# Row maxima of an attention kernel taken one iteration and twelve units ahead, in place of two iterations

## The chip, the cores and the metric

The kernel runs on one core of a Trainium2 chip. The metric is the device time of one execution in microseconds (us); the time before is the median of three runs.

The engines that matter here are TensorE (PE: matmuls; PEld is its weight load), VectorE (DVE), ScalarE (ACT), GpSimd (POOL), and SyncE (SP), which issues nearly all DMAs.

## The reference

Two layers, each a cross-attention and a mixture of experts, on 2048 tokens of 256 channels with a context of 1601 tokens. Only the attention is touched by the change:

```python
x = x + L0_xattn(layernorm(x), ctx, positions)   # rope, 16 heads of 16
x = x + L0_ffn(layernorm(x))                     # 8 experts, top 2
x = x + L1_xattn(layernorm(x), ctx)              # 16 heads of 16, no rope
x = x + L1_ffn(layernorm(x))                     # shared and routed experts

# both attentions:
scores = einsum('bhqd,bhkd->bhqk', q, k) / 4
out = einsum('bhqk,bhkd->bhqd', softmax(scores, -1), v) @ Wo
```

Softmax needs, for each query and head, the maximum of its scores (or something near it) before the exponentials.

## The kernel before

**Tiling.** One attention layer is 16 iterations (NIT): 4 blocks of 512 queries times 4 groups of 4 heads. An iteration goes through 13 blocks j of up to 128 keys (KT). For each j and each of the 4 heads of the group, PE computes a score tile of 128 keys by 512 queries (`scores`, L754), ACT takes its exponential (L1055), and one block later PE weighs the values with it (`weigh`, L724), which accumulates in PSUM bank 3. A score tile already contains minus the row maximum: two of the rows of the stacked queries QST hold it, and two rows of ones in KSTK multiply it.

**The maxima** are computed ahead, from the same products in the other orientation: a *unit* is two matmuls of 128 queries by 400 keys for an even and an odd head (`row_piece`, L698, banks 4 to 7) and one reduction of DVE over both (L1486). 32 units make the maxima of an iteration; a last reduction joins them into M16 (`row_maxima`, L1502). Then PE transposes M16 (the *T* piece, L691), DVE negates it into NMF (L1490), POOL splits it in two parts (`cut_maxima`, L1264 and L1266), and SP copies these with four DMAs into QST (`load_nm`, L478). PE waits for the last of them (`nm_loaded`) ahead of the first score of the iteration.

**Two iterations ahead.** While the scores of iteration it run, PE and DVE do the 32 units of it+2; the T piece for it+1 stands after the first four of them, since M16 for it+1 was complete at the end of the iteration before. Nothing can be ahead of the first two iterations, so a layer begins with a *head*: 16 wide pieces (four matmuls each, L713; one reduction over 128 by 1608 elements, L1512) for iteration 0, its transpose (L797), and 16 more for iteration 1. Iterations 14 and 15 have no units left; iteration 14 has only the T piece for 15. Both take their score tiles through six PSUM banks (TAIL_BANKS), where the others have three (0 to 2), since the units use the rest.

**Order.** Every engine runs its instructions in the order in which they are written. On PE this is `piece_order`, a string for each j: s is a score, M the next piece of the maxima, V a weighing. In the loop iterations it is "sMsMssVM" for even j and "ssMsVsM" for odd j: 33 places for 32 units and T. In iterations 14 and 15 it is "ssssV". A unit's matmuls wait until DVE has taken the unit two before it (`row_taken`).

**Normalization** of the iteration before runs beside it: ACT copies the sums (L1063), SP moves them (`move_sums`, L486), DVE inverts them after the 17th piece (`shares`, L1497), SP stores and broadcasts the inverses (`move_shares`, L491 and L496), POOL multiplies (`scale_sums`). In layer 0 SP also clears a part of a table in DRAM in each iteration (`clear_rows`, L469).

## Time and profile before

| what | us |
|---|---|
| median of 3 runs | 2172.5 (2169.53 to 2178.7) |
| the profiled execution, its own time | 2171.49 |
| its span, first to last instruction | 2169.7 |
| attention of layer 0, from its first wide piece to its last copy of sums | 634.8 |
| the same in layer 1 | 619.3 |
| PE busy in the span | 1824.2 (84%) |
| DVE busy in the span | 1572.2 (72%) |
| ACT busy in the span | 1185.0 (55%) |

The attention takes more than half of the span. The busy shares are means over stages: in the head PE and DVE work by turns, in the loop PE, DVE and ACT are all near full, in the last two iterations DVE has nothing to do. What a change of one stage is worth has to be read from the instructions in order of time in that stage.

### The profile page before, as it was taken

Reading aid. Unit: us, or ns where it says so; the run is one execution under the profiler, and the core shown is the slowest. Engines: PE = TensorE matmul, PEld = TensorE weight load, DVE = VectorE, ACT = ScalarE, POOL = GpSimd, SP = SyncE. Lnnn points to the kernel's source line nnn. Section 1 sums busy time; section 2 is a strip of 40 time slices with the busy share of each in tenths; the row PEclk is TensorE's granted clock in tenths of the full one; section 3 lists DMA queues with packets and bytes.
Section 4 is the critical chain, followed back from the end, with each engine's and each line's share of the span. In section 5 each row is a group of like instructions: output and inputs, shape, how many; then the busy total and the mean of one; then the engine's idle time right before and its main releaser. Section 6 shows DMA issues by size and latency. Waiting matters only on the chain.

```text
span 2169.7 us, 34747 instructions
## 1 busy us (share of the span) xinstructions
PE 1824.2 (84%) x11740; PEld 1082.6 (50%) x11740; DVE 1572.2 (72%) x2230; ACT 1185.0 (55%) x2209; POOL 486.5 (22%) x431
## 2 busy tenths in 40 slices
PE   6669888888888889997988888888885999788880
PEld 3244333333333378885633333333323999787780
DVE  8468888888886165555988888888835565788882
ACT  4103777777778733222067777777794212444540
POOL 0330011101110125542101011101113033545545
PEclk9856999999999989998599999999998899999995
DMA  6680111111110080001100000000015014111114
GB/s 170 178 151 8 26 26 27 26 27 27 26 28 7 23 114 20 19 0 54 54 16 14 19 14 19 14 19 14 12 34 176 7 37 168 35 48 44 48 34 121
DMA packets 83891, 103.38 MB, mean 48 GB/s; under 512 B 23034, under 2 KB 60802, under 8 KB 83650
## 3 DMA queue, kind: packets, MB, share of 16 engines
q1 hardware_dynamic: 80706, 93.47, 17.7%
q0 software_dynamic: 3072, 8.39, 1.2%
q8 instruction: 72, 1.18, 0.2%
q14 instruction: 41, 0.34, 0.1%
HBM read 70.93 MB, written 33.57 MB: 48 GB/s over the span
## 4 chain that ended last, share of the span: by engine, by line
PE 53%; DVE 17%; issue 16%; POOL 6%; ACT 4%; DMA 2%; SPq 1%; POOLq 0%; DVEq 0%; ACTq 0%
PE ps L724 17%; PE ps L754 12%; PE ps L698 9%; DVE MXC L1486 8%; PE ps L852 4%; PE ps L853 4%; PE ps L854 4%; ACT PR L1055 4%; DVE VHH L1705 3%; POOL HL L1330 3%; DVE M L1512 2%; PE ps L713 2%; DMA KSTK<-k_parts 1%; DVE VHF L1700 1%; POOL YG L1379 1%
## 5 line engine op out<-in xcount | busy, mean ns | idle before, releaser
L1055 ACT ACTIVATE PR<-ps 128x512 f32<-128x512 f32 (+1 forms) x1664 | 873.6, 621 | 352.7 <-PE ps L754 351.4
L1486 DVE TENSOR_REDUCE MXC<-ps 128x2 f32<-128x800 f32 (+1 forms) x896 | 840.1, 988 | 131.5 <-PE ps L698 129.5
L698 PE MATMUL ps<-KSTK,QST 62*128 62x400 f32 (+1 forms) x1792 | 386.9, 403 | 112.7 <-DVE MXC L1486 112.7
L754 PE MATMUL ps<-QST,KSTK 64*128 64x512 f32 (+1 forms) x1664 | 470.5, 417 | 6.1 <-DVE M L1512 3.9
L724 PE MATMUL ps<-PR,VG 128*32 128x512 f32 (+1 forms) x3328 | 445.6, 608 | 13.1 <-ACT PR L1055 11.3
L698 PEld LDWEIGHTS ps<-KSTK,QST 62*128 62x128 f32 x1792 | 189.7, 186 | 374.6 <-DVE MXC L1486 353.1
L754 PEld LDWEIGHTS ps<-QST,KSTK 64*128 64x128 f32 (+1 forms) x1664 | 215.1, 183 | 215.1 <-ACT PR L1055 191.5
L852 PE MATMUL ps<-VXH,VWH 128*128 128x256 f32 x624 | 177.8, 285 | 9.3 <-DVE VHF L1700 5.1
L853 PE MATMUL ps<-VXL,VWH 128*128 128x256 f32 x624 | 178.5, 286 | 0.0
L854 PE MATMUL ps<-VXH,VWL 128*128 128x256 f32 x624 | 178.1, 285 | 0.0
L1366 POOL TENSOR_TENSOR VWL<-RES,VWH 128x768 fp32r<-128x768 f32 x69 | 134.7, 1980 | 161.0 <-ACT VWH L1153 161.0
L1120 ACT ACTIVATE SG<-ps 128x256 f32<-128x256 f32 x156 | 60.0, 385 | 162.3 <-PE ps L854 148.8
L724 PEld LDWEIGHTS ps<-PR,VG 128*32 128x32 f32 (+1 forms) x3328 | 65.8, 108 | 147.6 <-ACT PR L1055 79.8
L1512 DVE TENSOR_REDUCE M<-ps 128x1 f32<-128x1608 f32 x64 | 114.3, 1828 | 21.7 <-PE ps L713 20.1
L852 PE MATMUL ps<-VWH,VHH 128*128 128x256 f32 x312 | 95.3, 306 | 40.1 <-DVE VHL L1707 37.0
L713 PE MATMUL ps<-KSTK,QST 62*128 62x402 f32 x256 | 105.8, 565 | 26.0 <-issue 13.7
L852 PEld LDWEIGHTS ps<-VXH,VWH 128*128 128x128 f32 x624 | 120.4, 193 | 9.8 <-DVE VHF L1700 5.3
L1255 POOL COPY VG<-V 128x768 f32<-128x768 f32 x64 | 31.9, 528 | 390.9 <-PE ps L724 390.6
L854 PEld LDWEIGHTS ps<-VXH,VWL 128*128 128x128 f32 x624 | 119.4, 191 | 0.0
L853 PEld LDWEIGHTS ps<-VXL,VWH 128*128 128x128 f32 x624 | 119.1, 191 | 0.0
L1100 ACT ACTIVATE HF<-ps,BIN 128x512 f32<-128x512 f32 x64 | 44.1, 689 | 136.6 <-PE ps L854 121.1
L1700 DVE TENSOR_TENSOR VHF<-SG,ps 128x256 f32<-128x256 f32 x156 | 65.1, 417 | 61.0 <-ACT SG L1120 60.4
(182 smaller groups left out, 2472.2 us busy)
## 6 DMA issues: line engine op xcount, KB each, us to landing
QST<-q_parts SPq DMA_DIRECT2D x192, 64.0 KB
RES<-in_w SPq DMA_DIRECT2D x24, 512.0 KB, 10.0
q_parts<-PARTS SPq DMA_DIRECT2D x16, 512.0 KB, 3.8
k_parts<-PARTS SPq DMA_DIRECT2D x16, 401.0 KB, 3.4
x_by_slot<-in_zeros SPq DMA_DIRECT2D x16, 368.0 KB, 7.4
XROWS<-x_by_slot SPq DMA_DIRECT2D x23, 256.0 KB, 2.7
y_by_slot<-YROWS SPq DMA_DIRECT2D x23, 256.0 KB, 2.1
KSTK<-k_parts SPq DMA_DIRECT2D x6, 800.5 KB
```

What stands on the lines that cost most here:

```text
L698: last = nc.tensor.matmul(ps[:, bank + odd_head, 0:w], QST[row:row + NROWS, kq * (HG // 2) + h, 128 * qt:128 * qt + 128], KSTK[row:row + N ...
L713: last = nc.tensor.matmul(ps[:, wide_banks(e) + ch, 0:WIDE], QST[row:row + NROWS, kq * (HG // 2) + h, 128 * qt:128 * qt + 128], KSTK[row:r ...
L724: last = nc.tensor.matmul(ps[32 * h:32 * h + 32, ACC, :], VG[u][0:rows, j, h, :], PR[p_slot(u, j, h // 2)][0:rows, h % 2, :], start=(j == ...
L754: nc.tensor.matmul(ps[0:KROWS[j], score_bank(tail, c), :], KSTK[row:row + NROWS + 2, head, 128 * j:128 * j + KROWS[j]], QST[row:row + NROW ...
L852: nc.tensor.matmul(dst, lh, rh, start=first, stop=False)
L853: nc.tensor.matmul(dst, lh, rl, start=False, stop=False)
L854: return nc.tensor.matmul(dst, ll, rh, start=False, stop=final)
L1055: nc.scalar.activation(PR[p_slot(u, j, h // 2)][0:rows, h % 2, :], ps[0:rows, score_bank(tail, HG * j + h), :], ACT.Exp, scale=DH ** -0.5) ...
L1366: nc.gpsimd.tensor_tensor(VWL[u][:, cols], RES[:, bass.ds(e, 1), cols].rearrange("p a b -> p (a b)"), VWH[u][:, cols].bitcast(f32), ALU.su ...
L1486: nc.vector.reduce_max(MXC[:, :, pair, ch], ps[:, bank:bank + 2, 0:MAXCOLS[ch][1]], AX.X).then_inc(row_taken, 1)
L1512: nc.vector.tensor_reduce(M16[:, pair:pair + 1], ps[:, wide_banks(e):wide_banks(e) + 4, 0:WIDE], AX.XY, ALU.max).then_inc(row_taken, 1)
L1700: nc.vector.tensor_tensor(VHF[c % 2][:, :], SG[c % 2][:, :], ps[:, c, VT:2 * VT], ALU.mult).then_inc(vhf_ready, 1)
```

## The change

The maxima now run one iteration and 12 units (LEAD) ahead. The head does the 16 wide pieces of iteration 0, its transpose, and then 12 ordinary units of iteration 1 in place of 16 wide pieces. Iteration it does the remaining 20 units of it+1, joins them, then the first 12 units of it+2; the T piece for it+1 comes after four of these, as the 25th of the 33 places and no longer the 5th. Iteration 14 has the last 20 units of iteration 15, at two per j, then T at j = 10; it takes its scores through three banks, as the loop does. Iteration 15 alone uses the six banks. The rest of the chain is moved to fit: DVE inverts the sums after the 9th piece, SP moves the shares ahead of the four DMAs of the maxima, and POOL scales the sums ahead of cutting the maxima.

```diff
+        UNITS_OF_ONE, LEAD, T_BEHIND = NPAIR // 2 * len(MAXCOLS), 12, 4
         def row_pieces(kind):
+            rest = [("M", c) for c in range(LEAD, UNITS_OF_ONE)]
             if kind == "loop":
-                pairs = NPAIR // 2 * len(MAXCOLS)
-                return [("M", c) for c in range(4)] + [("T", 0)] + [("M", c) for c in range(4, pairs)]
-            return [("T", 0)] if kind == "last but one" else []
-        ROWS_HEAD = NPAIR + 1 + NPAIR
+                return (rest + [("M", c) for c in range(T_BEHIND)] + [("T", 0)]
+                        + [("M", c) for c in range(T_BEHIND, LEAD)])
+            return rest + [("T", 0)] if kind == "last but one" else []
+        OF_NEXT = UNITS_OF_ONE - LEAD
+        ROWS_HEAD = NPAIR + 1 + LEAD
...
         def piece_order(kind, j):
-            if kind != "loop":
+            if kind == "last":
                 return "ssssV"
+            if kind == "last but one":
+                return "ssMsVsM" if j < OF_NEXT // 2 else "ssssVM" if j == OF_NEXT // 2 else "ssssV"
             return "sMsMssVM" if j % 2 == 0 else "ssMsVsM"
...
# SP, in each iteration
                         move_sums(l, n - 4, v)
+                        move_shares(l, n - 4, v)
                         load_nm(l, n - 2, (n - 2) % 4)
-                        move_shares(l, n - 4, v)
                         if l == 0:
                             clear_rows(n)
...
# PE, the head of a layer, after the wide pieces and the transpose of iteration 0
+                pe.wait_ge(q_loaded, 96 * (l * (NIT - 1) + 2) + PAD_LOADS * (l + 1))
+                for c in range(LEAD):
+                    row_piece(first + NPAIR + 1 + c, row_bank(0, c), "M", c, 1)
...
-                iteration(l, NIT - 2, 0, 2, 0, "last but one", first, 0)
-                iteration(l, NIT - 1, 1, 3, 0, "last", first + 1, 1)
+                iteration(l, NIT - 2, 0, 2, "last but one", first)
+                iteration(l, NIT - 1, 1, 3, "last", l * ROWS_LAYER + ROWS_LAYER, 0)
...
# POOL
                 def of_iteration(it, u, g):
+                    if it > 0:
+                        pool.wait_ge(pv_done, two + l * PV_LAYER + KT * it)
                     stage_v(l, it + 1, 1 - u, g)
+                    if it > 0:
+                        scale_sums(l, it - 1, 1 - u, (it - 1) // 2)
+                    cut_maxima(l, it + 1, first + ROWS_LOOP * it + (T_AT if it < NIT - 2 else OF_NEXT))
...
# DVE
+                    for k, (what, c) in enumerate(row_pieces(kind)):
+                        if k == OF_NEXT:
+                            row_maxima(first + ROWS_LOOP * it + k - 1)
...
-                        if k == 16 and with_shares:
+                        if k == 8 and with_shares:
                             shares(l, it - 1)
-                    row_maxima(first + ROWS_LOOP * it + ROWS_LOOP - 1)
```

What moves is seen on three places of two engines. A row is one instruction, or several alike with their count.

DVE, head of layer 0 and iteration 0, before (M from ps is a wide reduction, MXC a unit's, M from MXC joins the units, NMF is the negated maxima):

```order
L1512 TENSOR_REDUCE M_126<-ps 128x1 x16
L1515 MEMSET scrap 1x1
L1490 TENSOR_SCALAR NMF<-ps 16x128
L1512 TENSOR_REDUCE M_126<-ps 128x1 x16
L1515 MEMSET scrap 1x1
L1486 TENSOR_REDUCE MXC<-ps 128x2 x4
L1490 TENSOR_SCALAR NMF<-ps 16x128
L1486 TENSOR_REDUCE MXC<-ps 128x2 x28
```

The same place after the change:

```order
L1506 TENSOR_REDUCE M_126<-ps 128x1 x16
L1509 MEMSET scrap 1x1
L1487 TENSOR_SCALAR NMF<-ps 16x128
L1483 TENSOR_REDUCE MXC<-ps 128x2 x32
L1499 TENSOR_REDUCE M_126<-MXC 128x16
L1483 TENSOR_REDUCE MXC<-ps 128x2 x4
L1487 TENSOR_SCALAR NMF<-ps 16x128
L1483 TENSOR_REDUCE MXC<-ps 128x2 x8
```

The second 16 wide reductions are gone; 12 of the 32 unit reductions that now follow NMF belong to the head, 20 to iteration 0, and the second NMF has moved from after 4 units of the iteration to after 24.

DVE, iterations 13 to 15 of layer 0, before (R from S inverts the sums):

```order
L1486 TENSOR_REDUCE MXC<-ps 128x2 x4
L1490 TENSOR_SCALAR NMF<-ps 16x128
L1486 TENSOR_REDUCE MXC<-ps 128x2 x12
L1497 RECIPROCAL R_121<-S_120 128x16
L1486 TENSOR_REDUCE MXC<-ps 128x2 x16
L1502 TENSOR_REDUCE M_126<-MXC 128x16
L1490 TENSOR_SCALAR NMF<-ps 16x128
L1497 RECIPROCAL R_121<-S_120 128x16 x3
```

The same place after the change, from the inversion in iteration 13 on:

```order
L1494 RECIPROCAL R_121<-S_120 128x16
L1483 TENSOR_REDUCE MXC<-ps 128x2 x11
L1499 TENSOR_REDUCE M_126<-MXC 128x16
L1483 TENSOR_REDUCE MXC<-ps 128x2 x4
L1487 TENSOR_SCALAR NMF<-ps 16x128
L1483 TENSOR_REDUCE MXC<-ps 128x2 x17
L1494 RECIPROCAL R_121<-S_120 128x16
L1483 TENSOR_REDUCE MXC<-ps 128x2 x11
L1499 TENSOR_REDUCE M_126<-MXC 128x16
L1487 TENSOR_SCALAR NMF<-ps 16x128
L1494 RECIPROCAL R_121<-S_120 128x16 x2
```

Iteration 14 had one NMF and an inversion; now it has 20 unit reductions, the join and the NMF behind them.

PE, end of iteration 13 and start of 14 in layer 0, before (ps from QST,KSTK is a score, from PR,VG a weighing, from KSTK,QST a unit, from ident the T piece):

```order
L698 MATMUL ps<-KSTK,QST 128x402 x2
L754 MATMUL ps<-QST,KSTK 128x512 x4
L724 MATMUL ps<-PR_113,VG_73 32x512 x2
L724 MATMUL ps<-PR_114,VG_73 32x512 x2
L691 MATMUL ps<-ident,M_126 16x128
L754 MATMUL ps<-QST,KSTK 128x512 x4
```

PE, end of iteration 14 and start of 15 after the change:

```order
L703 MATMUL ps<-KSTK,QST 128x402 x2
L757 MATMUL ps<-QST,KSTK 128x512 x4
L729 MATMUL ps<-PR_113,VG_73 32x512 x2
L729 MATMUL ps<-PR_114,VG_73 32x512 x2
L696 MATMUL ps<-ident,M_126 16x128
L757 MATMUL ps<-QST,KSTK 128x512 x4
L729 MATMUL ps<-PR_111,VG_73 32x512 x2
L729 MATMUL ps<-PR_112,VG_73 32x512 x2
L757 MATMUL ps<-QST,KSTK 65x512 x4
L729 MATMUL ps<-PR_113,VG_73 32x512 x2
L729 MATMUL ps<-PR_114,VG_73 32x512 x2
L757 MATMUL ps<-QST,KSTK 128x512 x4
```

The last T piece stood in the first block of iteration 14, twelve blocks ahead of the scores that need it; now two blocks (the second of 65 keys) stand between it and the first scores of iteration 15, the last row.

## Rows read from the trace of the kernel before

**Rows 1.** Windows: us, busy us of each engine (instructions), granted clock, DMA share

```profile
core 0: us, PE busy (x) PEld busy (x) DVE busy (x) ACT busy (x) POOL busy (x), PEclk, DMA share, GB/s
156.30:187.10 30.80, 26.87 (x64) 18.65 (x65) 28.59 (x16) 0.00 (x0) 0.00 (x0) 0.50 0.00 0
187.10:222.00 34.90, 32.23 (x196) 13.57 (x196) 26.51 (x30) 25.03 (x47) 0.90 (x2) 0.85 0.04 13
297.60:333.00 35.40, 31.21 (x219) 11.96 (x218) 30.31 (x35) 28.00 (x53) 3.17 (x5) 1.00 0.13 28
693.00:718.50 25.50, 22.49 (x156) 6.00 (x156) 1.22 (x4) 24.91 (x52) 4.42 (x6) 1.00 0.03 8
```

**Rows 2.** Timeline (start, us, engine, line, what, count [idle before]): heads, layer 0 and 1

```profile
187.10 0.79 PE L754 MATMUL ps<-QST,KSTK 64*128 64x512 f32 x1 [1.93 <-DVE M L1512]
...
1058.28 3.04 PE L713 MATMUL ps<-KSTK,QST 62*128 62x402 f32 x8
1059.74 2.85 SPq L478 DMA_DIRECT2D QST<-NM  x4
1060.02 28.98 DVE L1512 TENSOR_REDUCE M<-ps 128x1 f32<-128x1608 f32 x16 [1.35 <-PE ps L713]
1089.05 0.79 PE L754 MATMUL ps<-QST,KSTK 64*128 64x512 f32 x1 [1.93 <-DVE M L1512]
```

**Rows 3.** Timeline: units in iteration 0 of layer 0, at the lower clock

```profile
188.34 3.69 DVE L1486 TENSOR_REDUCE MXC<-ps 128x2 f32<-128x800 f32 x4 [1.18 <-PE ps L698]
189.39 0.70 PE L698 MATMUL ps<-KSTK,QST 62*128 62x400 f32 x2
```

**Rows 4.** Timeline: steady loop of layer 0, from j = 9 to the next iteration

```profile
322.97 1.07 PE L724 MATMUL ps<-PR,VG 128*32 128x512 f32 x8
325.73 0.45 PE L698 MATMUL ps<-KSTK,QST 62*128 62x400 f32 x2 [0.67 <-DVE MXC L1486]
326.35 1.06 PE L724 MATMUL ps<-PR,VG 128*32 128x512 f32 x8
328.37 1.06 PE L724 MATMUL ps<-PR,VG 128*32 128x512 f32 x8
333.16 0.39 PE L754 MATMUL ps<-QST,KSTK 64*128 64x512 f32 x1
```

**Rows 5.** Timeline: the chain of the maxima in the same loop

```profile
338.72 0.28 PE L691 MATMUL ps<-ident,M 128*16 128x128 f32 x1
339.92 0.44 POOL L1266 TENSOR_TENSOR NM<-NMF,NM 16x128 fp32r<-16x128 f32 x1
340.55 3.16 SPq L478 DMA_DIRECT2D QST<-NM  x4
```

**Rows 6.** Timeline: iterations 14 and 15 of layer 0

```profile
692.26 0.40 PE L754 MATMUL ps<-QST,KSTK 64*128 64x512 f32 x1
704.38 16.77 ACT L1055 ACTIVATE PR<-ps 128x512 f32<-128x512 f32 x34
718.55 0.73 PE L754 MATMUL ps<-QST,KSTK 64*128 64x512 f32 x4
```

**Rows 7.** DMA issues of SP: count, KB each, median us from issue to landing

```profile
x_by_slot<-in_zeros SPq DMA_DIRECT2D x16, 368.0 KB, 7.4
...
S<-U SPq DMA_DIRECT2D x128, 2.0 KB, 1.7
```

**Rows 8.** Timeline: T pieces of iterations 0, 1 and 13 of layer 0

```profile
193.93 0.39 PE L691 MATMUL ps<-ident,M 128*16 128x128 f32 x1
231.04 0.28 PE L691 MATMUL ps<-ident,M 128*16 128x128 f32 x1
662.00 0.28 PE L691 MATMUL ps<-ident,M 128*16 128x128 f32 x1
```

**Rows 9.** Timeline: moving the sums in the same loop, and the eighth and ninth units

```profile
337.40 2.49 SPq L486 DMA_DIRECT2D S<-U  x4
342.01 1.89 DVE L1486 TENSOR_REDUCE MXC<-ps 128x2 f32<-128x800 f32 x2 [0.48 <-PE ps L698]
```

More of the change, by code:

```diff
@@ L342, in build @@
                  "k1": (16, False, SC, kd[1]), "q1": (24, False, QB, qd[1])}
+        UNITS_OF_ONE, LEAD, T_BEHIND = NPAIR // 2 * len(MAXCOLS), 12, 4
         def row_pieces(kind):
+            rest = [("M", c) for c in range(LEAD, UNITS_OF_ONE)]
             if kind == "loop":
[L350 to L354 removed]
+                return (rest + [("M", c) for c in range(T_BEHIND)] + [("T", 0)]
[3 more added lines that the diff above has]
+        ROWS_HEAD = NPAIR + 1 + LEAD
         ROWS_LOOP = len(row_pieces("loop"))
         T_AT = row_pieces("loop").index(("T", 0))
[L357 removed]
+        ROWS_LAYER = ROWS_HEAD + (NIT - 2) * ROWS_LOOP + len(row_pieces("last but one"))
         HEADS = HG * KT
@@ L534, in attention @@
                     move_sums(l, n - 4, n % 2)
+                    move_shares(l, n - 4, n % 2)
                     load_nm(l, n - 2, (n - 2) % 4)
[L536 removed]
                     if l == 1:
@@ L727, in weigh, with iteration @@
                 last.then_inc(pv_done, 1)
-            def iteration(l, it, u, g, g2, kind, first, tail=None, follows=True):
+            def iteration(l, it, u, g, kind, first, tail=None, follows=True):
                 pieces = row_pieces(kind)
@@ L741, in rows @@
                         pe.wait_ge(q_loaded, 96 * (l * (NIT - 1) + it + 2) + PAD_LOADS * (l + 1))
-                    if tail is not None:
-                        pe.wait_ge(row_taken, two + first + k)
-                    row_piece(first + k, row_bank(u, k) if tail is None else TAIL_ROWS, what, c, g2)
+                    row_piece(first + k, row_bank(u, k), what, c, (g + (1 if k < OF_NEXT else 2)) % NG)
                     at[0] = k + 1
@@ L776, in iteration @@
                             weigh(l, step - 1, j - 1, u)
-                    if kind != "loop":
-                        rows(j)
-                while at[0] < len(pieces):
-                    rows(KT)
+                assert at[0] == len(pieces)
             def attention(l):
@@ L1072, in iteration @@
                             copy_sums(l, it - 1)
-                for it in range(NIT - 2):
+                for it in range(NIT - 1):
                     iteration(it, it % 2)
-                iteration(NIT - 2, 0, 0)
-                iteration(NIT - 1, 1, 1)
+                iteration(NIT - 1, 1, 0)
                 copy_sums(l, NIT - 1)
@@ L1505, in attention @@
                 first = l * ROWS_LAYER
-                def wide_maxima(n):
-                    for pair in range(NPAIR):
-                        e = (NPAIR + 1) * n + pair
-                        dve.wait_ge(row_ready, first + e + 1)
-                        nc.vector.tensor_reduce(M16[:, pair:pair + 1], ps[:, wide_banks(e):wide_banks(e) + 4, 0:WIDE],
-                                                AX.XY, ALU.max).then_inc(row_taken, 1)
-                    dve.wait_ge(row_taken, two + first + (NPAIR + 1) * n + NPAIR)
-                    nc.vector.memset(scrap[:, 28:29], 0.0).then_inc(m16_ready, 1)
@@ L1517, in attention @@
-                wide_maxima(0)
-                row_piece(l, -1, first + NPAIR, wide_banks(NPAIR), "T", 0)
-                wide_maxima(1)
-                def iteration(it, u, with_shares=True):
-                    for k, (what, c) in enumerate(row_pieces("loop")):
-                        if k == 0:
-                            dve.wait_ge(m16_ready, l * NIT + it + 2)
+                for pair in range(NPAIR):
+                    dve.wait_ge(row_ready, first + pair + 1)
+                    nc.vector.tensor_reduce(M16[:, pair:pair + 1], ps[:, wide_banks(pair):wide_banks(pair) + 4, 0:WIDE],
+                                            AX.XY, ALU.max).then_inc(row_taken, 1)
@@ new lines, in attention, with iteration @@
+                dve.wait_ge(row_taken, two + first + NPAIR)
+                nc.vector.memset(scrap[:, 28:29], 0.0).then_inc(m16_ready, 1)
+                row_piece(l, -1, first + NPAIR, wide_banks(NPAIR), "T", 0)
+                for c in range(LEAD):
+                    row_piece(l, 0, first + NPAIR + 1 + c, row_bank(0, c), "M", c)
+                def iteration(it, u, kind="loop", with_shares=True):
+                    for k, (what, c) in enumerate(row_pieces(kind)):
+                        if k == OF_NEXT:
+                            row_maxima(first + ROWS_LOOP * it + k - 1)
+                            if kind == "loop":
+                                dve.wait_ge(m16_ready, l * NIT + it + 2)
@@ L1535, in attention @@
                 iteration(NIT - 3, 1)
-                row_piece(l, NIT - 2, first + ROWS_LOOP * (NIT - 2), TAIL_ROWS, "T", 0)
-                for n in range(NIT - 3, NIT):
+                iteration(NIT - 2, 0, "last but one")
+                for n in range(NIT - 2, NIT):
                     shares(l, n)
```

39 lines of the change are left out of this document (13 added, 26 removed).

## The prediction

> **What bounds the kernel now.** I read the busy shares by windows first, then the instructions in order of time in the head, the loop and the last two iterations of an attention, and then the times to landing of DMAs, since the change lives in these three stages only.
>
> In the head, DVE is the bound: the second set of 16 wide reductions takes 28.98 us without a break between them, while PE waits for each to free its banks, and nothing else runs on ACT or SP [rows 1, 2]. From the first wide matmul of iteration 1 to the first score it is 1089.05 - 1058.28 = 30.77 us in layer 1, and in layer 0, where it ends with the score at 187.10, the window is 30.80 long [rows 1, 2]. The clock granted there is 0.50, the 1.2 GHz level, and in the following iteration it is 0.85 on the mean [rows 1].
>
> The loop is bound by PE with DVE close behind. PE is busy for 31.21 of 35.40 us, DVE for 30.31 [rows 1]; two blocks j with 5 units take 328.37 - 322.97 = 5.40 us from one weighing to the next but one, of which PE stands still for 0.67 us until DVE frees a bank [rows 4]. An iteration takes (662.00 - 231.04) / 12 = 35.91 us [rows 8].
>
> In iterations 14 and 15 ACT is the bound: 34 exponentials in 16.77 us without a break, 0.493 us each, 1.97 us a block [rows 6]. Iteration 14 takes 718.55 - 692.26 = 26.29 us from its first score to that of iteration 15 [rows 6], with DVE idle [rows 1]. So units are nearly free for DVE there, but not for PE, which is busy for 22.49 of 25.50 us [rows 1].
>
> **The change part by part.** Each part counts twice, once a layer.
>
> *Head.* It loses the 30.77 us above and gains 12 units. At the lower clock four unit reductions took 3.69 us, 0.92 each without a break, and the two matmuls of the third took 0.70 us, less than one reduction [rows 3]. So DVE sets the pace again. PE runs two units ahead: about 1.0 us until the first reduction starts, ten reductions of 0.92, and 0.7 us for the last unit's matmuls, after which the score can go: 1.0 + 9.2 + 0.7 = 10.9, with a semaphore 11.0 us. The last two reductions run beside the first scores. Gain 30.77 - 11.0 = 19.8 us. Bounds: with all 12 reductions on the path and the wide piece's start of 1060.02 - 1058.28 = 1.74 us [rows 2] it is 12.8, gain 18.0; with no start at all 9.9, gain 20.9. Twice: -39.5 us (-36 to -41.7). The maxima of iteration 0 had all of the second set to travel; in layer 1 SP issues them from 1059.74 to 1062.59 [rows 2], and with 1.7 us to landing, as for the small copies of the sums [rows 7], they are there at 1064.3. The first score would come at 1069.3, so they stay hidden, by 5 us. In layer 0 PE waits for a load of keys ahead of 156.3; that holds up the units as it did the wide pieces, and costs the same.
>
> *Loop.* 32 units, a join, a transpose and an inversion before and after; the sum of work is the same. What matters is the chain behind T, which now has the end of the iteration only. From T to the end of the second cut on POOL it is 339.92 + 0.44 - 338.72 = 1.64 us, SP starts at +1.83 and issues for 3.16 [rows 5], and the last lands some 1.7 later: 6.7 us. T now stands one score behind the weighing of j = 9, that is 1.0 + 0.3 us after 322.97, at 324.3; the first score of the next iteration is at 333.16 [rows 4], 8.8 us later. So 2.1 us are left, and the loop costs nothing; without this cover each us of lateness would cost 26 us, for 13 starts in each of two layers. The queues it is moved past: SP does the shares first, which are ready long before; POOL's scaling comes first too, ahead of T by several us; the clearing DMA in layer 0 moves behind the maxima and ahead of the next load of queries. The inversion after the ninth piece waits for the sums, and the units behind it on DVE and, two units on, PE would wait with it. SP issues that copy until 337.40 + 2.49 = 339.89, landed 341.6; the ninth reduction ends at 342.01 + 1.89 = 343.9 [rows 7, 9]. 2.3 us are left. The join moves away from the boundary, where two blocks of three units meet, to a place where DVE has an idle third of a microsecond; I count zero for both.
>
> *Iteration 14.* It gains 20 units on PE. An iteration of the loop has 31.21 / 35.40 x 35.91 = 31.7 us of PE work, iteration 14 has 22.49 [rows 1]: 9.2 us for 32 units, 0.29 each. A block with two units takes (5.40 - 0.67 - 0.29) / 2 = 2.22 us if DVE never holds it up, and 2.70 at the mean pace of the loop. Two reductions are 1.9 us, well below either, so I take 2.3, near the lower end: 23.0 us for ten blocks. To these come 0.5 us for the boundary (35.91 is 0.8 over 6.5 pairs of 5.40; 0 to 0.8) and 1.97 for the four scores and the weighing ahead of T [rows 6]. The two blocks behind T need 3.9 us at ACT's pace, but the chain needs 1.83 + 2.85 + 1.7 = 6.4 [rows 2, 5, 7], so PE waits some 2.2 us for the maxima of iteration 15, and the weighing of the last block behind them. First score to first score: 23.0 + 0.5 + 1.97 + 6.4 = 31.9, against 26.29: +5.6 us. With 2.22, no boundary and a landing at once, 28.9: +2.6; with 2.70, 0.8 and 3.16 us to issue, 36.5: +10.2. Twice: +11.2 us (+5 to +20). Iteration 15 takes the six banks as before.
>
> *The clock.* The start of iteration 0 runs at the lower level: 193.93 - 187.10 = 6.83 us to T, where the same stretch in the loop takes 338.72 - 333.16 = 5.56, and the next interval is 37.11 against 35.91 [rows 2, 4, 5, 8]. That is 2.5 us in layer 0. If the rise comes during the 12 units, up to that much is won in each layer (5 in all); if it comes as long after the first score as now, nothing. I take nothing, as iteration 0 of before is the nearest row.
>
> Sum: -39.5 + 11.2 = -28.3 on the profiled execution's 2171.49, giving 2143.2. The median of the runs is 1.0 above that execution, so the forecast is 2144.
>
> **The rivals.**
>
> *The clock rises later.* What the trace shows: 30.8 us with PE busy for 26.87 of them were granted 0.50 throughout, and the rise came in iteration 0 [rows 1]. The Trainium skill (TensorE: Matmul & The Clock Gate, Part 1: The HAM clock gate) says that throttled is the default state and that activity releases it. The trace agrees that the clock rises after work, though this stretch of work did not raise it. As a mechanism of this kernel: the work of the head that is removed may be missing, and the slow stretch last as much longer behind the first score. Against it: that work released nothing in 30 us. At the slow rate of 6.83 / 5.56, 19.8 us longer cost 4.5 us a layer, 9 in all: 2153.
>
> *The maxima come too late in every iteration* (the slower side). The landing of these DMAs is not in the trace, only that of like ones: 1.7 us for the sums, but 7.4 for the clearing of the table, 368 KB on the same queue [rows 7]. PE begins to wait when landing takes over 1.7 + 2.1 = 3.8 us, and 28.3 us are lost again at 1.1 us more (26 starts), so from 4.9 us on the kernel is slower than before. At 7.4 it is 3.6 x 26 = 94 us in the loop and 11 more at iteration 15: 2144 + 105 = 2249. Against it: the four copies are as small as those of the sums, and the shares and the queries have landed long before.
>
> *DVE waits for the sums* after the ninth piece. The 2.3 us may go where the clearing is still under way when the next queries are loaded. At 1 us beyond the slack in each of 26 iterations the time is 2170, no change; in layer 0 alone, 2157.
>
> *The change doesn't do what it says*: the head would not end earlier if something else ended last there. The candidate, the maxima of iteration 0, has 5 us to spare, so I give this little.
>
> **How the numbers follow.** Forecast 0.76, clock later 0.07, sums late 0.07, maxima late 0.07, the rest 0.03. The forecast's own bounds are -41.7 + 5 - 5 = -41.7 and -36 + 20 = -16, so 2131 to 2156 on the median; both ends need all terms at one side. The range is 2135 to 2157, which takes in the clock rival and the milder half of the sums. About 0.5% (11 us) can be told from no change: faster means below 2161.6. Faster 0.82, same 0.10, slower 0.08.
>
> **What would show each step.** Head: the first score 11 us after the first unit (layer 0 near 167.4), DVE without a break in between. Loop: T pieces 35.9 us apart, PE's idle time before the first score of an iteration not put down to DMA. Iteration 14: blocks of 2.2 to 2.7 us, T at its 11th, and a wait of PE for 2 us before iteration 15's first score. A longer interval between T pieces, or DVE idle ahead of its inversion, would make the prediction wrong; a granted clock that stays at 0.50 well into iteration 0 would make it too low.

## The result, and the profile after

| | before | after |
|---|---|---|
| median of four runs each, us | 2173.67 (2169.53 to 2178.7) | 2142.29 (2141.05 to 2145.11) |
| the profiled execution | 2171.49 | 2141.13 |
| granted clock, mean of it | 0.928 | 0.939 |
| DVE busy / PE busy in the span | 1572.2 / 1824.2 | 1573.7 / 1803.3 |

The ratio is 0.9851, with a 95% interval of 0.9831 to 0.9871: 31 us faster on the medians, 30.4 between the profiled executions. The forecast was 2144, 28.3 us faster.

The head, in order of time (start, us, engine, line, what, count [idle before]; L703 is now a unit's matmul, L1483 its reduction, L757 a score, L729 a weighing, L696 T, L483 the maxima's transfers). It answers to [rows 2, 3]:

```profile
154.92 1.04 PE L703 MATMUL ps<-KSTK,QST 62*128 62x400 f32 x4 [11.88 <-issue]
155.66 10.88 DVE L1483 TENSOR_REDUCE MXC<-ps 128x2 f32<-128x800 f32 x12 [12.30 <-PE ps L703]
165.29 0.63 PE L757 MATMUL ps<-QST,KSTK 64*128 64x512 f32 x1
...
1040.82 1.14 PE L703 MATMUL ps<-KSTK,QST 62*128 62x400 f32 x4
1042.28 2.84 SPq L483 DMA_DIRECT2D QST<-NM  x4
1051.20 0.62 PE L757 MATMUL ps<-QST,KSTK 64*128 64x512 f32 x1
```

From the first unit to the first score it is 10.37 us in layer 0 and 10.38 in layer 1, in place of 30.80 and 30.77. DVE reduces without a break, 0.907 us a unit. In layer 1 the maxima of iteration 0 are issued by 1045.12, 6.1 us ahead of the score.

The windows (us, busy us of each engine with instructions, granted clock, DMA share, GB/s), which answer to [rows 1]: the head of layer 0, the first 5.1 us of its iteration 0, the whole of that iteration, a steady stretch, and eight of the ten blocks with units of iteration 14:

```profile
154.90:165.30 10.40, 7.85 (x25) 3.61 (x25) 9.64 (x11) 0.00 (x0) 0.00 (x0) 0.50 0.00 0
165.30:170.40 5.10, 5.10 (x21) 2.47 (x22) 4.76 (x6) 3.76 (x7) 0.00 (x0) 0.50 0.30 77
165.30:200.00 34.70, 31.42 (x204) 12.87 (x201) 29.37 (x34) 26.48 (x50) 0.89 (x2) 0.93 0.05 13
372.00:408.00 36.00, 32.08 (x223) 12.45 (x222) 30.64 (x35) 28.08 (x53) 4.46 (x6) 1.00 0.13 27
670.56:691.41 20.85, 20.18 (x128) 8.34 (x128) 15.19 (x17) 16.90 (x34) 2.55 (x2) 1.00 0.04 9
```

The head is still granted 0.50, the 1.2 GHz level; iteration 0 of layer 0 has 0.93, where it had 0.85 over its first 34.9 us [rows 1].

The loop, around the join (L1499) and T (answers to [rows 4, 5]):

```profile
402.57 1.00 DVE L1483 TENSOR_REDUCE MXC<-ps 128x2 f32<-128x804 f32 x1 [0.35 <-PE ps L703]
403.60 0.22 DVE L1499 TENSOR_REDUCE M<-MXC 128x16 f32<-128x64 f32 x1
403.94 3.69 DVE L1483 TENSOR_REDUCE MXC<-ps 128x2 f32<-128x800 f32 x4
407.91 0.28 PE L696 MATMUL ps<-ident,M 128*16 128x128 f32 x1
409.75 3.17 SPq L483 DMA_DIRECT2D QST<-NM  x4
416.55 0.39 PE L757 MATMUL ps<-QST,KSTK 64*128 64x512 f32 x1
```

The last row is the first score of the next iteration, 8.64 us behind T, and PE has not waited for a DMA ahead of it. T pieces are (658.45 - 228.89) / 12 = 35.80 us apart, before 35.91 [rows 8]. Before, every second iteration had a longer break of DVE behind the join than the others; the timeline of the kernel before shows a place without it and the next one, with it (L1502 joins, L1486 reduces):

```profile
406.29 0.22 DVE L1502 TENSOR_REDUCE M<-MXC 128x16 f32<-128x64 f32 x1
406.64 3.69 DVE L1486 TENSOR_REDUCE MXC<-ps 128x2 f32<-128x800 f32 x4
...
442.13 0.22 DVE L1502 TENSOR_REDUCE M<-MXC 128x16 f32<-128x64 f32 x1
442.76 3.69 DVE L1486 TENSOR_REDUCE MXC<-ps 128x2 f32<-128x800 f32 x4 [0.41 <-PE ps L698]
```

Where the longer break stands, the iteration took 36.06 to 36.12 us in layer 0, elsewhere 35.8. DVE's loop holds two iterations, and its turn, where the loop starts over, stood behind every second join; after the change no turn stands there and all iterations take 35.8. That the turn is the cause is read from this place alone.

Iteration 14 and the start of 15 in layer 0, which answer to [rows 6]:

```profile
677.30 2.06 ACT L1055 ACTIVATE PR<-ps 128x512 f32<-128x512 f32 x4 [0.54 <-PE ps L757]
678.38 1.06 PE L729 MATMUL ps<-PR,VG 128*32 128x512 f32 x8
680.99 0.64 PE L729 MATMUL ps<-PR,VG 128*32 128x512 f32 x4
...
695.50 0.28 PE L696 MATMUL ps<-ident,M 128*16 128x128 f32 x1
697.17 2.85 SPq L483 DMA_DIRECT2D QST<-NM  x4
700.29 1.07 PE L729 MATMUL ps<-PR,VG 128*32 128x512 f32 x8
701.29 0.49 PE L757 MATMUL ps<-QST,KSTK 64*128 64x512 f32 x1
702.47 0.73 PE L757 MATMUL ps<-QST,KSTK 64*128 64x512 f32 x3 [0.69 <-ACT PR L1055]
```

A block with two units takes 680.99 - 678.38 = 2.61 us, and ACT does four exponentials in 2.06 and then stands still for 0.54. PE is busy for 20.18 of the 20.85 us of eight such blocks, 2.52 a block. The blocks behind T take 2.8 to 3.0. The first score of iteration 15 comes right behind a weighing, at 701.29, so iteration 14 took 34.18 us from its first score at 667.11, before 26.29. That first score then stands alone: the next three wait for its exponential.

### The profile page after: what moved, and what is told of

It reads as the page before. It is cut to its first block, busy times and chain, and to the rows that moved or that the text cites. A ratio compares the mean times of both kernels' runs of the same rounds, so it can differ in the third digit from the quotient of the medians.

```text
span 2139.4 us, 34755 instructions
## 1 busy us (share of the span) xinstructions
PE 1803.3 (84%) x11740; PEld 1062.9 (50%) x11740; DVE 1573.7 (74%) x2262; ACT 1188.2 (56%) x2209; POOL 487.0 (23%) x431
## 4 chain that ended last, share of the span: by engine, by line
PE 55%; DVE 16%; issue 15%; POOL 6%; ACT 4%; DMA 2%; SPq 1%; POOLq 0%; DVEq 0%; ACTq 0%
PE ps L729 19%; PE ps L757 13%; PE ps L703 9%; DVE MXC L1483 9%; PE ps L852 4%; PE ps L853 4%; PE ps L854 4%; DVE VHH L1699 3%; POOL HL L1327 3%; ACT PR L1055 3%; DMA KSTK<-k_parts 1%; DVE VHF L1694 1%; POOL YG L1376 1%; POOL PARTS L1246 1%; DVE M L1506 1%
## 5 line engine op out<-in xcount | busy, mean ns | idle before, releaser
L1483 DVE TENSOR_REDUCE MXC<-ps 128x2 f32<-128x800 f32 x960 | 899.4, 987 | 153.8 <-PE ps L703 150.8
L703 PE MATMUL ps<-KSTK,QST 62*128 62x400 f32 (+1 forms) x1920 | 427.6, 410 | 125.0 <-DVE MXC L1483 113.1
L757 PE MATMUL ps<-QST,KSTK 64*128 64x512 f32 (+1 forms) x1664 | 486.8, 416 | 7.2 <-ACT PR L1055 4.7
L729 PE MATMUL ps<-PR,VG 128*32 128x512 f32 (+1 forms) x3328 | 444.5, 606 | 6.9 <-ACT PR L1055 6.2
L703 PEld LDWEIGHTS ps<-KSTK,QST 62*128 62x128 f32 x1920 | 209.7, 188 | 397.2 <-DVE MXC L1483 361.7
L757 PEld LDWEIGHTS ps<-QST,KSTK 64*128 64x128 f32 (+1 forms) x1664 | 222.8, 183 | 225.5 <-ACT PR L1055 208.0
L729 PEld LDWEIGHTS ps<-PR,VG 128*32 128x32 f32 (+1 forms) x3328 | 65.7, 108 | 136.7 <-issue 70.8
L852 PE MATMUL ps<-VWH,VHH 128*128 128x256 f32 x312 | 95.2, 305 | 40.2 <-DVE VHL L1701 37.1
L1263 POOL TENSOR_TENSOR NM<-NMF,ZERO 16x128 fp32r<-16x128 f32 x32 | 14.3, 447 | 410.4 <-DVE NMF L1487 410.4
L1327 POOL TENSOR_TENSOR HL<-HF,HH 128x512 fp32r<-128x512 f32 x64 | 82.6, 1290 | 102.3 <-DVE HH L1665 102.3
L1701 DVE TENSOR_TENSOR VHL<-VHF,VHH 128x256 fp32r<-128x256 f32 x156 | 101.0, 648 | 5.3
```

Source lines behind the costliest of these rows:

```text
L703: last = nc.tensor.matmul(ps[:, bank + odd_head, 0:w], QST[row:row + NROWS, kq * (HG // 2) + h, 128 * qt:128 * qt + 128], KSTK[row:row + N ...
L729: last = nc.tensor.matmul(ps[32 * h:32 * h + 32, ACC, :], VG[u][0:rows, j, h, :], PR[p_slot(u, j, h // 2)][0:rows, h % 2, :], start=(j == ...
L757: nc.tensor.matmul(ps[0:KROWS[j], score_bank(tail, c), :], KSTK[row:row + NROWS + 2, head, 128 * j:128 * j + KROWS[j]], QST[row:row + NROW ...
L852: nc.tensor.matmul(dst, lh, rh, start=first, stop=False)
L1327: nc.gpsimd.tensor_tensor(HL[v][:, c, :], HF[c % 2][:, :], HH[v][:, c, :].bitcast(f32), ALU.subtract).then_inc(hl_ready, 1)
L1483: nc.vector.reduce_max(MXC[:, :, pair, ch], ps[:, bank:bank + 2, 0:MAXCOLS[ch][1]], AX.X).then_inc(row_taken, 1)
```

## The experiments

The theory after the result: the head gains what DVE's reductions say; in the loop the maxima have some 2 to 3 us to spare; and iteration 14 loses not by its units but by its banks. It ran on six score banks before, and the units now take three of these. The rival there was that the units' own work makes the block long.

**lead_32.** All units back in the head, so that iteration 14 has only T, but still on three banks.

```diff
-UNITS_OF_ONE, LEAD, T_BEHIND = NPAIR // 2 * len(MAXCOLS), 12, 4
+UNITS_OF_ONE, LEAD, T_BEHIND = NPAIR // 2 * len(MAXCOLS), 32, 4
...
 # last but one
+    return "sssVsM" if j == 0 else "sssVs"
```

> The changed kernel with LEAD 32 in place of 12, so that all 32 units of a lead stand in the head again and none in iteration 14, which now holds only the transpose, but still runs its scores on three banks (order sssVs, the changed kernel's own order with the units taken out). Head back to 30 to 31.5 us. Theory (the three banks set iteration 14: a weighing of 0.99 us, then the fourth score, its exponential, the third score of the next block, and the next weighing, 2.6 us in a ring whatever stands between): its blocks stay at 2.5 to 2.7 us, iteration 14 takes 33 to 35 us from its first score to that of iteration 15, and the run is 14 to 18 us slower than the kernel before: 2187 to 2192. Rival (the units' own work makes the block long): without units the blocks fall to 2.0 to 2.1 us, iteration 14 to 26 to 28 us, and the run is within 4 us of the kernel before, 2170 to 2178.

Measured: 2181.97 us, 1.0044 (1.0013 to 1.0075) of before. The timeline of its iteration 14:

```profile
686.74 0.62 PE L757 MATMUL ps<-QST,KSTK 64*128 64x512 f32 x3
...
700.02 0.50 PE L757 MATMUL ps<-QST,KSTK 64*128 64x512 f32 x1 [0.46 <-ACT PR L1055]
700.45 1.06 PE L729 MATMUL ps<-PR,VG 128*32 128x512 f32 x8
...
703.04 1.07 PE L729 MATMUL ps<-PR,VG 128*32 128x512 f32 x8
...
719.61 0.49 PE L757 MATMUL ps<-QST,KSTK 64*65 64x512 f32 x2
```

It is 2.59 to 2.61 us a block without any unit. The first row holds the first score of iteration 14; the two scores of the last row are the last of iteration 14 and the first of iteration 15. So iteration 14 takes 719.6 - 686.7 = 32.9 us, just under the theory's 33 to 35 and far from the rival's 26 to 28. Of the 7.9 us that it gained in the changed kernel, the three banks and their order make 32.9 - 26.3 = 6.6, and the units and the late T at most 1.3. The third score of a block waits for the exponential of the fourth score of the block before, which sits in the same bank, and that one stood behind the weighing. Weighing, fourth score, its exponential, third score of the next block and the next weighing thus form a ring, and the block is as long as it. The head took 28.35 us, less than I put down, since 32 units cost less than 16 wide pieces; so the run came out 5 us under the theory's range. From 32 to 12 units the head lost 28.35 - 10.37 = 17.98, 0.90 us a unit. Its T pieces are 35.81 us apart, without the longer break in every second iteration: there the join stands behind the turn of DVE's loop.

The Trainium skill (Perfetto Trace Analysis, Optimizing Tensor Performance) advises rotating independent matmul groups through banks, so that their evacuation overlaps the next matmuls. The traces agree: 1.96 us a block on six banks before, 2.6 on three in lead_32.

**v_split_14** and **v_split_all.** If the whole weighing in the ring is the trouble, half of it should help.

```diff
 # iteration 14 (v_split_14), or every iteration (v_split_all); a, b: query columns 0 to 255, 256 to 511
-"ssMsVsM"
+"ssMsasMb"
```

> The changed kernel, but in iteration 14 each weighing is cut by its query columns into two halves of 256, one ahead of the fourth score and one behind it (block 1 stays whole, since it opens the accumulation). PE's work in columns is the same, with twice the weight loads. Theory (the ring of three banks with a whole weighing of 0.99 us in it): the ring loses half a weighing, so that blocks with two units go from 2.61 to 2.1 to 2.3 us and the ones without from 2.8 to 3.0 to 2.1 to 2.4; iteration 14 goes from 34.2 to 28.5 to 31 us, and the run from 2142 to 2130 to 2137, with a wait for the maxima ahead of iteration 15 of up to 1 us as the next thing that is late. Rival (the work of two units on PE and VectorE makes the block): blocks stay at 2.55 to 2.65, the run at 2140 to 2144.

> The same halving of the weighing in every iteration of the loop too. Theory (the loop's pair of blocks, 5.40 us, is set by VectorE's five reductions of 0.94 us and PE's wait of 0.67 us for their two pairs of banks, not by the scores' ring): the pair stays at 5.1 to 5.4 us, the distance from transpose to transpose at 34 to 35.8 us, and the run gets 0 to 45 us out of the loop beside what iteration 14 gives: 2090 to 2137. Rival (the ring sets the loop as it sets iteration 14): the pair falls to 4.6 to 5.0, the iteration to 31 to 33 us, the run to 2015 to 2070. A second rival, the doubled weight loads and the second wait cost PE more than the ring gives: the iteration grows over 35.8, the run over 2142.

Measured: 2144.29 us, 0.9872 (0.9852 to 0.9892), and 2162.47 us, 0.9952 (0.9934 to 0.9971): no gain, and a loss of about 20 us against the changed kernel. First a block of iteration 14 and windows of v_split_14 (L731 weighs), then a steady window of v_split_all:

```profile
682.16 0.64 PE L731 MATMUL ps<-PR,VG 128*32 128x256 f32 x8
682.73 0.50 PE L760 MATMUL ps<-QST,KSTK 64*128 64x512 f32 x2
683.58 0.64 PE L731 MATMUL ps<-PR,VG 128*32 128x256 f32 x8
684.75 0.64 PE L731 MATMUL ps<-PR,VG 128*32 128x256 f32 x8
```

```profile
682.00:690.00 8.00, 8.00 (x78) 3.36 (x80) 5.97 (x7) 6.41 (x14) 2.56 (x2) 1.00 0.07 21
703.00:711.00 8.00, 7.25 (x28) 2.08 (x28) 0.00 (x0) 4.87 (x10) 0.00 (x0) 0.57 0.02 3
```

```profile
372.00:408.00 36.00, 35.33 (x318) 14.81 (x316) 30.81 (x35) 27.73 (x53) 4.46 (x6) 1.00 0.15 27
```

Half a weighing holds PE for 682.73 - 682.16 = 0.57 us, the whole one for 0.99. The ring is opened, but PE itself is now busy all the time, and the block stays at 2.60. So the theory of v_split_14 fell, and the rival's figures came out, 2.55 to 2.65 a block. The rival's cause is not the whole of it, since lead_32 has the same block without units: the ring makes 2.60 alone, and PE's work makes it too once the ring is cut this way. The changed kernel has both, and no run tells there how much of the block each would leave. In the loop PE's 32.08 us become 35.33 and the iteration 36.47 us, the second rival. Iteration 14 as a whole does get 1.0 us shorter in v_split_14, 33.2 us; but the window from 703 on shows the clock at 0.57, of which below, and from the last T to the last weighing it is 2.4 us longer in layer 0 and 0.9 in layer 1, which takes the gain back.

**t_behind_8.** T four units later in the loop.

```diff
-UNITS_OF_ONE, LEAD, T_BEHIND = NPAIR // 2 * len(MAXCOLS), 12, 4
+UNITS_OF_ONE, LEAD, T_BEHIND = NPAIR // 2 * len(MAXCOLS), 12, 8
```

> The changed kernel with the transpose of the maxima four units later in each loop iteration (piece 28 in place of 24; iteration 14 is not touched). In the changed kernel's trace 8.7 us lie between the transpose and the next iteration's first score, and 5.0 us between the transpose and the end of the issue of the four transfers of maxima, which had landed 1.3 us after that at the latest. Four units are 4.3 us of a loop iteration, so that 4.4 us would be left. Theory (the loop has a slack of 2.1 to 3.4 us for the maxima and no more): PE waits for the maxima at the start of every iteration, 0.9 to 2.0 us each, 27 of them, and the run is 24 to 54 us slower than the changed kernel, 2166 to 2196. Rival (the wait is taken back within the iteration, since VectorE bounds the loop and works off its queue meanwhile): the wait stands in the trace but the distance of the transposes stays under 36.2, and the run at 2142 to 2153.

Measured: 2214.13 us, 1.0187 (1.0161 to 1.0214), dearer than the theory's range. Timeline and two windows:

```profile
425.00 0.28 PE L696 MATMUL ps<-ident,M 128*16 128x128 f32 x1
427.30 3.17 SPq L483 DMA_DIRECT2D QST<-NM  x4
431.64 0.50 PE L757 MATMUL ps<-QST,KSTK 64*128 64x512 f32 x1 [1.05 <-DMA QST<-NM]
433.25 1.86 PE L729 MATMUL ps<-PR,VG 65*32 65x512 f32 x8
```

```profile
425.00:433.00 8.00, 6.21 (x41) 2.68 (x39) 5.46 (x7) 5.03 (x10) 0.90 (x2) 1.00 0.08 13
433.00:441.00 8.00, 7.55 (x33) 2.84 (x33) 4.28 (x6) 4.87 (x10) 1.00 (x2) 0.57 0.46 87
```

The wait is 1.05 us, as the theory says, and ends 431.64 - 430.47 = 1.17 us behind the end of the last issue: that is the landing. But behind it the granted clock drops to 0.57, most of the window at the 1.2 GHz level, and a weighing takes 1.86 us in place of 1.06. Layer 0's iterations take 38.58 us on the mean, 2.8 more, and layer 1's 39.9, in a profiled execution of 2229.14 us, the longest of the four.

**tail_start.** The lone first score of iteration 15. `score_before` says how many scores back the exponential lies that must be done first.

```diff
-return {0: 4, 1: 2, HEADS - 1: 2}.get(c, 3) if tail is None else (4, 1, 2)[c]
+return {0: 4, 1: 2, HEADS - 1: 2}.get(c, 3) if tail is None else (4, 2, 4)[c]
```

> The changed kernel with one wait loosened: the second and third score of iteration 15 wait for the last user of their own bank (two and four scores back) and no longer for the exponential of the first score of iteration 15. In the changed kernel's trace that first score stands alone at 701.29, and the next three follow at 702.47, after 0.69 us of waiting for ScalarE. Theory (this wait empties the pipeline once per layer): the next scores follow at once, iteration 15 ends 0.8 to 1.1 us sooner per layer, and the run is 1.5 to 2.3 us shorter, 2140 to 2141. Rival (iteration 15 is set by its exponentials, which catch up): no change, 2142. The difference is near what a measurement can tell, so the trace decides.

Measured: 2142.78 us, 0.9858 (0.9832 to 0.9883). From the last T to the last weighing it is 32.14 and 32.13 us, in place of 32.81 and 32.82: 0.68 us a layer, less than expected, and too little to be seen in the time.

**old_queues.** The sums behind the maxima again.

```diff
 # SP
-move_shares(l, n - 4, v)
 load_nm(l, n - 2, (n - 2) % 4)
+move_shares(l, n - 4, v)
 # POOL
-scale_sums(l, it - 1, 1 - u, (it - 1) // 2)
 cut_maxima(l, it + 1, first + ROWS_LOOP * it + (T_AT if it < NIT - 2 else OF_NEXT))
+scale_sums(l, it - 1, 1 - u, (it - 1) // 2)
 # DVE
-if k == 8 and with_shares
+if k == 16 and with_shares
```

> The changed kernel with that part of the change undone which moved the sums ahead of the maxima: the shares go out behind the maxima on SP, the scaling stands behind the maxima's cut on GpSimd, and VectorE's inversion stands behind piece 16 in place of piece 8. The transpose stays at piece 24. Theory (with the late transpose the shares would come too late for the next sums): the shares' transfers start some 5.0 us behind the transpose and need a store, four issues of 0.7 us and two landings, 6 to 8 us, then the scaling of 1.0 us, so that U is free 12 to 14 us behind the transpose, while ScalarE's copy of the next sums wants it 8.7 us and one block of 2.7 us behind it; ScalarE and with it PE wait 0.6 to 2.6 us in each iteration, and the run is 16 to 70 us slower than the changed kernel, 2158 to 2212. Rival (the order of the two queues is free, as in the kernel before): transposes 35.8 to 35.9 us apart, 2142 to 2145. A second rival concerns the 0.1 us by which the iterations of the changed kernel, and of the one with all 32 units in the head, are shorter than before: if the earlier sums are its cause, the iterations here are at least 35.9 again.

Measured: 2149.42 us, 0.989 (0.9864 to 0.9915). In the loop almost nothing happens (35.83 us from T to T): my 12 to 14 us behind T were too many. POOL has scaled the sums some 11.0 us behind T there, and ACT copies the next ones at 11.6; in one iteration of each layer the copy waits for POOL, and these take 36.37 and 36.26 us. The loss is at iteration 15, where six banks and no units bring the copy of the sums sooner: POOL is done 706.86 - 696.34 = 10.5 us behind T, and the copy has waited 1.44 us (timeline, POOL's scaling and ACT's copy):

```profile
705.59 1.27 POOL L1274 TENSOR_TENSOR ODD<-U,SHARES 128x512 f32<-128x512 f32 x1 [7.61 <-DMA SHARES<-reciprocals]
706.95 0.60 ACT L1063 ACTIVATE U<-ps 128x512 f32<-128x512 f32 x1 [1.44 <-POOL ODD L1274]
```

From the last T to the last weighing it takes 35.46 us, 2.65 more in each layer. The clock falls there too, as it does not in the changed kernel: 0.57 are granted over the 8 us from 703 in layer 0, 0.79 over those from 1597 in layer 1. So the 2.65 us hold the wait and the slower clock together, and the run does not part them. With that, the new order of the queues is worth 5 us at the layers' ends, next to nothing in the loop, and does not explain the 0.1 us by which the loop got shorter.

**six_banks, six_banks_10.** Iteration 14 with its units early, T early, and six banks behind T; then the same with ten units of lead.

```diff
-if kind == "last but one":
-    return "ssMsVsM" if j < OF_NEXT // 2 else "ssssVM" if j == OF_NEXT // 2 else "ssssV"
+if kind == "last but one" and j >= 8:       # below 8 as in the loop
+    return "sssVsM" if j == 8 else "ssssV"  # with ten: "ssMsVsM", "sssVsM", "ssssV"
...
-TAIL_BANKS = (0, 1, 2, 4, 5, 6)             # from the first score of iteration 15
+TAIL_BANKS, TAIL0 = (0, 1, 2, 4, 5, 6), 36  # from block 9 of 14 (with ten: block 10, LEAD 10, T_BEHIND 2)
```

> The changed kernel with iteration 14 put together anew: its 20 units stand in blocks 0 to 7 in the loop's own order (three and two in turn), the transpose in block 8 in place of 10, and from block 9 on the scores of iterations 14 and 15 go round six banks, since the units' banks are free then; each score waits for the last user of its own bank alone. Theory (three banks make 2.6 us a block without units too, six banks make 2.0; a pair of the loop's blocks takes 5.4): eight blocks of 2.7, one of 2.6, four of 2.0 to 2.1, so that iteration 14 takes 31.5 to 33 us in place of 34.2 from its first score to that of iteration 15, and the lone first score costs nothing more; 2.2 to 3.7 us per layer, the run 2135 to 2138. No wait for the maxima: four blocks of 2.0 lie behind the transpose, over the 5.7 us from the transpose to the first score that the halved weighing showed. Rival (the early blocks grow by what the late ones give, or the clock falls where PE waits, as it did with the halved weighing): 2141 to 2146.

> The same with a lead of ten units in place of twelve, and two units between the join of the maxima and their transpose in place of four, so that the transpose stays at piece 24 of the loop; in iteration 14 the 22 units stand in blocks 0 to 8, the transpose in block 9, and the six banks begin with block 10. Theory (a unit costs 0.90 us in the head, as the head of 32 units against the one of 12 shows, 28.35 and 10.37 us, and in iteration 14 no more than the 0.3 us by which a block on three banks with units is longer than one on six banks): the head falls to 8.6 us, iteration 14 grows by 0.5 to 0.8, and the run is 2.0 to 2.6 us shorter than with twelve: 2133 to 2136. Rival (two units, 2.2 us of the loop, are not enough to cover the last reduction of 0.94 us, the join and VectorE's backlog): PE waits for the join in each iteration, 0.3 to 1.5 us, 27 times, and the run is 2143 to 2176.

Measured: 2135.12 us, 0.9826 (0.9799 to 0.9853), and 2126.91 us, 0.9783 (0.9758 to 0.9808), the best of all. The end of iteration 14 with ten units (L694 is T, L727 weighs):

```profile
689.10 0.28 PE L694 MATMUL ps<-ident,M 128*16 128x128 f32 x1
...
690.35 1.06 PE L727 MATMUL ps<-PR,VG 128*32 128x512 f32 x8
692.01 1.07 PE L727 MATMUL ps<-PR,VG 128*32 128x512 f32 x8
694.00 1.06 PE L727 MATMUL ps<-PR,VG 128*32 128x512 f32 x8 [0.31 <-ACT PR L1053]
```

Blocks of 2.0 us return behind T. From the T of iteration 13 to the last weighing it is 69.86 us in the changed kernel and 67.17 with six banks, 2.7 us a layer: 2.2 of them in iteration 14, the rest at the start of iteration 15, whose next scores no longer wait for the lone first one. Ten units brought more than I put down: 1.8 us a layer in the head (10.38 to 8.58), and the T pieces are 35.57 us apart in place of 35.80.

**t_behind_2** asks whether that comes from the join's place or from T's.

```diff
-UNITS_OF_ONE, LEAD, T_BEHIND = NPAIR // 2 * len(MAXCOLS), 12, 4
+UNITS_OF_ONE, LEAD, T_BEHIND = NPAIR // 2 * len(MAXCOLS), 12, 2
```

> The changed kernel with the transpose two units earlier (piece 22 in place of 24); lead and join (ahead of piece 20) stay. With a lead of ten, the join ahead of piece 22 and the transpose at piece 24, the loop's iteration came out at 35.57 us in place of 35.80. Theory (it is the join's place: ahead of piece 20 it falls where VectorE has no slack, and the pair of blocks ahead of the transpose then takes 2.26 in place of 2.03 us): the distance of the transposes stays at 35.75 to 35.85, the run at 2140 to 2144. Rival (it is the number of units between join and transpose): 35.5 to 35.65, the run at 2135 to 2138.

Measured: 2147.93 us, 0.9892 (0.9866 to 0.9919), T pieces 35.94 us apart. Slower than either side said, so T's place counts as well. What six_banks_10 has is the join ahead of piece 22 with T at 24; the block ahead of T (one block, not the pair that the expectation names) takes 2.0 us there and 2.25 in the changed kernel, with the join ahead of piece 20. Which of the engines makes the 0.14 us of t_behind_2 was not settled.

**lead_10** is six_banks_10 without the six banks.

```diff
-UNITS_OF_ONE, LEAD, T_BEHIND = NPAIR // 2 * len(MAXCOLS), 12, 4
+UNITS_OF_ONE, LEAD, T_BEHIND = NPAIR // 2 * len(MAXCOLS), 10, 2
```

> The changed kernel with a lead of ten units and two between join and transpose, but iteration 14 on three banks with two units a block, so that its transpose stands in block 11 in place of 10. Theory (what the lead gives in the head, 0.9 us a unit, and the join's new place in the loop, 0.22 us an iteration, is there without the six banks, but the maxima need 5.7 us from the transpose to the next iteration's first score, and one block of 3.0 us is left behind it): 3.6 and 5.8 us gained, 2.4 to 2.8 us of waiting per layer ahead of iteration 15, and up to 3.5 us per layer more if the clock falls behind the wait, as it did behind waits of 1 us with the later transpose: 2138 to 2145. Rival (iteration 15's start has slack for it, as the changed kernel's has shown none): 2132 to 2135.

Measured: 2145.12 us, 0.9876 (0.9851 to 0.9902), with 35.57 us from T to T. At the end of iteration 14:

```profile
694.92 0.28 PE L696 MATMUL ps<-ident,M 128*16 128x128 f32 x1
696.58 2.85 SPq L483 DMA_DIRECT2D QST<-NM  x4
700.62 0.79 PE L757 MATMUL ps<-QST,KSTK 64*128 64x512 f32 x1 [2.45 <-DMA QST<-NM]
703.25 1.93 PE L729 MATMUL ps<-PR,VG 65*32 65x512 f32 x8
```

The maxima need 700.62 - 694.92 = 5.70 us from T to the score; with T one block later they are 2.45 us late, the clock falls behind the wait, and all that the head and the loop gave is gone.

**six_banks_8** goes two units further.

```diff
-UNITS_OF_ONE, LEAD, T_BEHIND = NPAIR // 2 * len(MAXCOLS), 10, 2
+UNITS_OF_ONE, LEAD, T_BEHIND = NPAIR // 2 * len(MAXCOLS), 8, 2
...
 # last but one, blocks 9 and up
+    return "ssMsVs" if j == 9 else "sMsssV" if j == 10 else "ssssV"
```

> The kernel with six banks, a lead of eight units, two between join and transpose (join ahead of piece 24, transpose at piece 26); in iteration 14 the 24 units stand in blocks 0 to 9, the transpose early in block 10, where the six banks begin. Theory (two units of the head are 1.8 us a layer; the maxima need 5.7 us from transpose to first score, and piece 26 leaves some 8 us in the loop and 5.9 us at the end of iteration 14): no wait for the maxima, head 6.8 us, and the run is 2 to 5 us shorter than with a lead of ten, 2122 to 2125, where the join's new place does no harm. Rival one (the join ahead of piece 24 falls where VectorE has no slack, as ahead of piece 20): the iteration goes from 35.57 to 35.8, the run to 2127 to 2130. Rival two (the maxima come too late in every iteration, and the clock falls behind the wait, as with the transpose at piece 28): over 2160.

Measured: 2135.78 us, 0.9836 (0.9812 to 0.9861). The head falls to 6.78 us, but the T pieces are 35.82 us apart, the first rival, and that alone is (35.82 - 35.57) x 26 = 6.5 us. PE does not wait for maxima in the loop. The run is longer than that rival's 2127 to 2130; what else it lost against ten units was not traced.

## Why the prediction was right, and where it was off

By its own steps, on the profiled executions and both layers together:

| step | forecast, us | measured, us |
|---|---|---|
| head | -39.5 | -40.8 |
| loop | 0 | -2.6 |
| iteration 14 | +11.2 | +15.8 |
| clock in iteration 0 | 0 | -1.5 |
| start of iteration 15 | not counted | +1.4 |

*Head: right.* DVE sets the pace at 0.907 us a unit (0.92 taken), and the start cost 0.74 us in place of 1.0. (SP did not quite stand still in the head before, as the prediction has it: it issued the maxima of iteration 0 there [rows 2].) The price of 0.90 a unit held for 32, 10 and 8 units too.

*Loop: right in that nothing waits, off by 2.6 us.* The chain behind T was priced at 6.7 us and needs 6.2 in the loop, (409.75 + 3.17 - 407.91) + 1.17: I counted the landing's 1.7 us from the end of SP's issue, where 1.17 to 1.19 remain. So the slack is 8.64 - 6.2 = 2.4 us, not 2.1, and t_behind_8 shows what lies beyond it. At the end of a layer SP issues for 2.85 us in place of 3.17, and the chain is 5.70. The join's move, counted zero, gave 0.1 us an iteration, (35.91 - 35.80) x 24 = 2.6. That it was the turn of DVE's loop is read from the break in every second iteration and from lead_32, where the join stands behind the turn; no run moved the turn by itself. The sums were never late; that rival was worth its small chance, and old_queues shows that the order was needed at the layers' ends only.

*Iteration 14: the step that was mis-sized,* at +7.9 us a layer against +5.6. It is "I take 2.3", for a block with two units: it measured 2.61, inside the bounds of 2.22 and 2.70. I worked it out from PE's and DVE's work and left the banks out; lead_32 shows that three banks alone make 2.60. PE's work was priced too low as well: PE is busy for 2.52 us a block, where 2.22 was the lower bound. (The 22.49 us of PE work in iteration 14, from which a unit's 0.29 came, are those of a window of 25.5 us; scaled to the 26.29 of the iteration they are 23.2, and a unit is 0.26.) The wait of 2.2 us for the maxima ahead of iteration 15 did not come: the two blocks behind T took 5.8 us in place of 3.9, again for the banks, and T to landing 5.70, which by the margin of 0.1 us just fits. Two errors that partly cancel.

*Clock:* the first 5.1 us behind the first score of layer 0 were granted 0.50, before some 11, which gave back 1.8 us there; in layer 1 it cost 0.3 more. The rival that it rises later did not come.

*Start of iteration 15:* a wait that stood ahead of iteration 14 before, and moved with the banks; tail_start takes 0.68 us of it away.

The sum of the measured steps is -27.7. Of the remaining 2.7 us, 1.4 are an earlier first unit in layer 0, behind the wait for the keys; in the runs of this study that unit came between 154.5 and 156.8, so this is no part of the change. Another 0.9 lie between the two attentions (from layer 0's last weighing to layer 1's first unit 312.5 us, before 313.4), where the edit changes nothing; 0.4 were not traced.

That 2144 came so near to 2142.29 is in part luck. Iteration 14 and the start of 15 cost 6.0 us more than was counted, and the head, the loop, the clock and the unexplained rest gave 8.1 us more, of which only the head's 1.3 rests on a step that had been priced.

## What to carry to other kernels

Cost a moved piece of work by the ring that the place around it runs in (bank, exponential, score, weighing), as well as by the work it brings: a block took 2.6 us with two units and with none. A head that is shortened pays at a known price per unit, and the limit is the chain from the last dependent step to its reader (here 5.7 us at a layer's end and 6.2 in the loop), so first make room behind that step, then shorten the head further. Look at where a join falls: at 0.1 to 0.25 us an iteration its place was worth 3 to 6 us here.
